# All-chunk attention: the order of squares and query copy on ScalarE, and of two value projections on TensorE

### What is the reference?

```python
def _L0_xattn_ref(v, k, q, wq, bq, wk, bk, wv, bv, wo, bo):
    qh = _split_heads(q @ wq + bq, B)
    kh = _split_heads(k @ wk + bk, B)
    vh = _split_heads(v @ wv + bv, B)
    logits = jnp.einsum('bhqd,bhkd->bhqk', qh, kh) / jnp.sqrt(jnp.float32(DEPTH))
    weights = jax.nn.softmax(logits, axis=-1)
    attn = jnp.einsum('bhqk,bhkd->bhqd', weights, vh)
    concat = attn.transpose(0, 2, 1, 3).reshape(B, S, D_MODEL)
    return concat @ wo + bo
...
x = _layernorm(x + _L0_attn_ref(x, ...), axis=-1)
x = _layernorm(x + _L0_xattn_ref(ctx_1024, ctx_1024, x, ...), axis=-1)
x = _layernorm(x + _L0_ffn_ref(x, ...), axis=-1)
```

### Which lines change?

On ScalarE the squares of chunk `n - 1` are taken ahead of the copy of the queries of chunk `n + 2`, at the last pair of chunk `n`. On TensorE, at the second pair, the first half of the values of chunk `n + 1` is projected (into `z1`) ahead of the second half of the values of chunk `n` (into `z0`), whose projection waits until the logarithm of the variance has been read out of `z0`. No instruction is added or removed.

```diff
@@ PE: beside @@
                     if n == 0 and inside(n, 1):
                         pe.wait_ge(k_copied, n + 2)
                         keys.project_q(pe, g, z1[:], n + 1)
+                if pr == 1:
+                    if inside(n, 1):
+                        pe.wait_ge(q_copied, 2 * n + 4)
+                        keys.project_v(pe, z1, 0, 1 - u)
                 if pr == V_AT:
                     if inside(n, -1) and norm.has(n - 2):
                         pe.wait_ge(norm.logvar_ready, norm.count(n - 2))
                     keys.project_v(pe, z0, 1, u)
-                if pr == 1:
-                    if inside(n, 1):
-                        pe.wait_ge(q_copied, 2 * n + 4)
-                        keys.project_v(pe, z1, 0, 1 - u)
@@ ACT: beside @@
-                if pr == 3 and inside(n, 2):
-                    copy_q(n + 2, u)
                 if pr == 3 and norm.has(n - 1):
                     norm.square(act, n - 1)
                     if n == LAST:
                         norm.root(act, n - 1)
+                if pr == 3 and inside(n, 2):
+                    copy_q(n + 2, u)
```

### Where does the old version spend its time?

One profiled execution on the slowest core, in us unless ns is written; L12 is line 12 of the kernel. 1 busy time (PEld: TensorE's weight loads), 2 busy tenths in 40 slices (PEclk: granted clock), 3 DMA queues, 4 the chain that ended last, 5 costly groups with the idle time before them and its releaser, 6 DMA issues. The chain is left out here.

```text
span 640.4 us, 11188 instructions; the slowest of 8 cores (631.6 to 640.4 us)
## 1 busy us (share of the span) xinstructions
PE 578.3 (90%) x4508; PEld 404.1 (63%) x4508; DVE 394.5 (62%) x710; ACT 332.7 (52%) x563; POOL 195.3 (30%) x165
## 2 busy tenths in 40 slices
PE   5899999977899899989899999798899997988997
PEld 2677777745667666767656564465468873555774
DVE  1655555688677677766157874899957723424454
ACT  3277677844677767675355616300024514555755
POOL 1345678650001000000015524122362103441653
PEclk9999999999999999999899999999989999889999
DMA  8900000002111211120000005000000000200000
GB/s 215 312 25 2 1 1 0 1 10 50 31 34 39 50 30 36 37 33 1 1 2 1 1 2 198 1 1 0 1 3 2 3 3 4 83 1 0 1 1 17
DMA packets 23091, 19.74 MB, mean 31 GB/s; under 512 B 18368, under 2 KB 20160, under 8 KB 22144
## 3 DMA queue, kind: packets, MB, share of 16 engines
q1 hardware_dynamic: 23040, 19.03, 11.6%
HBM read 15.09 MB, written 0.26 MB: 24 GB/s over the span
## 5 line engine op out<-in xcount | busy, mean ns | idle before, releaser
L985 ACT ACTIVATE s_E<-s_E 128x1024 f32<-128x1024 f32 x36 | 38.1, 1059 | 69.6 <-DVE s_E L1056 69.6
L849 PE MATMUL s_s_ps<-s_Kbd,s_Qbd 128*128 128x512 f32 x216 | 60.4, 415 | 8.3 <-DVE s_E L1056 8.3
L1054 DVE TENSOR_REDUCE s_top<-s_s_ps 128x16 f32<-128x1024 f32 x36 | 44.1, 1224 | 37.2 <-PE s_s_ps L849 25.3
L1298 POOL TENSOR_TENSOR s_h<-s_u,s_a 128x512 f32<-128x512 f32 x16 | 20.2, 1282 | 144.3 <-ACT s_u L1267 144.3
L849 PEld LDWEIGHTS s_s_ps<-s_Kbd,s_Qbd 128*128 128x128 f32 x216 | 38.7, 192 | 17.2 <-issue 9.4
L876 PEld LDWEIGHTS s_o_ps<-s_Vbd,s_PT 128*64 128x64 f32 x1152 | 36.5, 138 | 19.1 <-ACT s_PT L1017 14.7
L1056 DVE TENSOR_TENSOR s_E<-s_s_ps,s_top 128x1024 f32<-128x1024 f32 x36 | 44.1, 1225 | 1.2
L876 PE MATMUL s_o_ps<-s_Vbd,s_PT 128*64 128x18 f32 x1152 | 40.1, 212 | 4.0 <-ACT s_PT L1017 4.0
L1017 ACT COPY s_PT<-s_t_ps 128x512 f32<-128x512 f32 x72 | 38.4, 586 | 7.3 <-PE s_t_ps L863 6.9
L2371 ACT ACTIVATE s_share<-s_E 128x128 f32<-128x128 f32 (+7 forms) x8 | 5.5, 693 | 66.3 <-DVE s_E L2499 66.3
L863 PE MATMUL s_t_ps<-ident,s_E 128*128 128x128 f32 x288 | 39.0, 279 | 0.0
(11 more groups left out here) (485 smaller groups left out, 1466.5 us busy)
## 6 DMA issues: line engine op xcount, KB each, us to landing
s_Kbd<-s_K SPq DMA_DIRECT2D x112, 32.0 KB
s_C<-in_ctxT SPq DMA_DIRECT2D x9, 256.0 KB, 2.9
others<-in_xT SPq DMA_DIRECT2D x1, 1792.0 KB, 14.1
s_raw_experts<-in_s_gate SPq DMA_DIRECT2D x1, 1280.0 KB, 8.0
s_raw_experts<-in_s_up SPq DMA_DIRECT2D x1, 1280.0 KB, 11.4
s_raw_experts<-in_s_down SPq DMA_DIRECT2D x1, 1280.0 KB, 5.6
s_w_down<-in_s_down SPq DMA_DIRECT2D x1, 1024.0 KB, 11.1
s_raw_experts<-in_s_gate SPq DMA_DIRECT2D x1, 1024.0 KB, 12.7
```

The source lines that it names most:

```text
L849: mm = pe.matmul(s_ps[:, b], Qbd[u][:, q, at], Kbd[:, u, k, at], start=(q == 0), stop=(q == k == 1 and not masked))
L985: act.activation(E[:, pr % 2], E[:, pr % 2], ACT.Exp, scale=DH ** -0.5).then_inc(exp_ready, 1)
L1054: dve.tensor_reduce(top[:, e], s, AX_X, ALU.max).then_inc(top_ready, 1)
```

### How long did it take before?

| | before |
|---|---|
| median, lowest, highest of 3 runs | 655.55, 642.72, 675.76 us |
| profiled execution | 642.21 us, span of its slowest core 640.4 us |
| spans of the 8 cores | 631.6 to 640.4 us |
| mean granted TensorE clock, by core | 0.986 to 0.996 |
| busy share of the span: PE, DVE, ACT, POOL | 90%, 62%, 52%, 30% |
| scores (L849), mean of one matmul | 415 ns, 6 a pair |
| maximum (L1054), difference (L1056), mean | 1224 ns, 1225 ns |
| exponential (L985), transposed copy (L1017), mean | 1059 ns, 586 ns |
| L985's idle time, released by the difference | 69.6 us of ACT, 36 times |
| start of the query copy (L669) in three successive chunks | 232.18, 253.19, 274.19 us |

### What happened to the run time?

The kernel now needs 0.98% more time.

| | before | after |
|---|---|---|
| median of all runs, 7 each | 639.82 us | 646.47 us |
| lowest, highest | 638.77, 675.76 us | 644.14, 648.74 us |
| profiled execution | 642.21 us | 646.47 us |
| mean granted TensorE clock, by core | 0.986 to 0.996 | 0.976 to 0.988 |
| PE waiting for the transposed copy (L876 <- L1017), matmuls, whole span | 4.0 us | 11.7 us |

The ratio of after to before is 1.0098, with a 95% interval of 1.0067 to 1.0129: 6.3 us slower. Of the three runs known ahead of the prediction two had been disturbed (655.55 and 675.76 us), which is why the median of before now stands at 639.82 us.

What follows compares the result with a forecast made beforehand. The prediction took a loop of PE, DVE and ACT, 21.0 us per chunk with no engine full, as the bound; 3.8 us on the profiled 642.2 us made 646, and it stated 647 us, range 642 to 660.

Steps and rivals of the forecast that it cites:

- ACT's swap gains nothing: At a chunk's boundary, the variance's 1.17 us idle goes, but PE waits a step later for the transposed copy: gain nothing.
- the rival: ACT and DVE have hidden slack, the variance's wait comes back in full: 7 us off, 635 us; no separate chance given.
- It costs 0.63 us a chunk, by way of DVE: Queries copied 0.63 us later delay DVE's low part, maximum and difference, then ACT's exponential; the loop grows about 0.6 us.
- The term of the sum, 3.8 us: Chunks 0 to 5 copy queries at the boundary: 6 x 0.63 = 3.8 us slower, hardly 0.6%.
- PE's swap is worth 0: The other value projection fills PE's 0.27 us wait for the logarithm, but PE then waits for the transposed copy: worth 0.
- The base: Profiled 642.2 us, to which the sum was added; earlier runs scattered up to 675.8 us with a median of 655.55.

### Why was the prediction wrong where it was, and right where it was?

**The main cause.** The change is 6.3 us slower (ratio 1.0098, interval 1.0067 to 1.0129) for two reasons of like size. First, ACT starts the query copy 0.52 us later in each of six chunks, and DVE, which takes its instructions in order, makes the copy's low part ahead of the next maximum; so maximum, difference, exponential and everything behind them slide. A chunk takes 21.53 instead of 21.01 us, from one chunk's squares to the next's. From ACT's work on the last pair of chunk 0 to the squares of chunk 6 it is 128.67 us with ACT's swap alone and 125.88 us before, 2.8 us more, both on cores without a clock fall: 0.52 us in each of five chunks and 0.2 us at the sixth.

Second, both swaps together make TensorE's granted clock fall now and then: 15 of 48 chunk intervals (six on each of eight cores) in one execution and 13 in another were 0.6 to 1.6 us too long, against none before, and the clock's mean was 0.92 or 0.93 in each of these and 1.00 in all others. That is 2.3 us on a mean core and 3.5 us on each of the two slowest. So the stage grew by 5.1 us on the mean core and by 6.3 us on those two. That the latter equals the 6.3 us of the timed runs is in part chance, since the slowest core of before, at 640.4 us against 631.6 us for its fastest, lost time elsewhere; when both kernels were timed on one chip, the mean of the cores' spans went from 636.6 to 642.5 us, and of these 5.9 us some 0.8 us is not accounted for.

**"ACT's swap gains nothing": right.** The prediction held that TensorE's matmuls for the variance would no longer wait, and that the wait would come back one step later; the rival, that it would be gained in full (7 us off), did not happen. The variance's wait for the squares (1.17 us) went, and the next weighing waited 1.14 us for the transposed copy, which comes behind both ACT operations in either order.

**"It costs 0.63 us a chunk, by way of DVE": right in mechanism, somewhat large.** With this swap alone the chunk grew by 0.52 us. The squares last 0.61 us, but ACT starts its next instruction 0.52 us after their start; the start of the next one, and not the duration, is what pushes. The term of the sum, 3.8 us, measured 2.8 us on the trace; the timed runs gave 4.0 us with an interval of 2.6 to 5.4. That the path runs through DVE is shown: with the low part moved behind the maximum, and ACT's order left as changed, a chunk took 20.68 us and the kernel was even faster than before (ratio 0.9975, interval 0.9955 to 0.9996). How much of that gain the move would bring with ACT's old order was not run. The Trainium skill's page "TensorE: Matmul & The Clock Gate" calls ScalarE's, VectorE's and GpSimd's queues strictly first in, first out (opening table, the row on the engine queue depth). The trace agrees: the scores were done at 235.36 us and DVE's maximum started at 237.23, behind the low part.

**"PE's swap is worth 0": the step of the mechanism that failed.** The prediction held that projecting the other values first only fills a wait for the logarithm, ahead of a wait that ends no sooner. By itself it is worth 0 (ratio 1.0016, interval 0.9995 to 1.0037, a chunk of 21.01 us). Beside ACT's swap it is not: 15 and 13 clock falls in the two executions with both swaps, 1 with ACT's alone, none with PE's alone. It fills the wait for the logarithm, so that PE's pause is no longer split (0.58 and 0.35 us with ACT's swap alone) but stands in one piece ahead of the second weighing of a chunk (0.80 us), one pair behind another pause of 1.14 us. PE's granted clock then drops to the lower of its two levels for a while: eight transposes took 1.59 us instead of 1.09 and six score matmuls 2.83 instead of 1.64. The prediction had counted PE's idle time only as time waited and had no term for what it does to the clock. With matmuls on constants, whose result nothing uses, put into both pauses the loop was as slow (21.53 us) but no interval was long, and the ratio was 1.0047 (1.0019 to 1.0075); with the second pause alone filled, 6 of 48 had a clock fall and the ratio was 1.0053 (1.0033 to 1.0072). Both lie clear of the repeat of the changed kernel (1.0110, 1.0080 to 1.0139) and overlap a little with its first measurement (1.0067 to 1.0129); the stronger proof is the count of falls.

**The base: the step that turned the stated number the wrong way.** The prediction's sum was 3.8 us slower, added to the profiled 642.2 us, but its 647 us stands below the 655.55 us given as the time before. As stated it was a gain of over 1%, and what was measured is a loss of 1%. The median of all seven runs of before is 639.8 us. The argument pointed the right way and the stated number the wrong one: the forecast should have named the base it was added to and said slower outright. That 647 comes so close to the 646.47 measured is luck: the base was 2.4 us too high and the loss 2.5 us too small.

**What stays open.** Why the pauses tip the clock in this arrangement is not resolved: with PE's swap alone there are pauses of 1.16 and 0.80 us in a chunk too, and no fall. The difference seen is the place of the first pause, which is there ahead of the variance instead of behind it. Which chunk of which core falls was not found to follow a pattern.

### What carries over to other kernels?

Before an instruction is put ahead of another on one engine, look at what a third engine does with the one that is pushed back: here ACT's reorder gained PE nothing, and cost 0.5 us a chunk because DVE had the pushed result in front of the work on the loop. Work moved into a wait gains nothing if a later wait ends at the same time; it merges pauses, and merged pauses of TensorE can cost its clock, here 2.3 us on a mean core. Where a move is worth making, the consumer in the way is often the better thing to move: here DVE's low part, put into DVE's own idle time, turned the loss of 6.3 us into a gain of 1.6 us.

### What did the runs show of the hardware?

- TensorE's granted clock fell with pauses of only 1.14 and 0.80 us, in a stage where PE was busy 2.72 and 3.07 of 4 us just before. One fall made a chunk 0.6 to 1.6 us longer.
- As much idle time in other places brought hardly any falls: pauses of 1.15, 0.58 and 0.35 us in a chunk with ACT's swap alone, 1 fall in 48 intervals, and 1.16 and 0.80 us with PE's swap alone, none, against 15 and 13 with both swaps (1.14 and 0.80 us).
- Four and two matmuls on constants, put into those two pauses, removed all these falls; where there was no pause they cost 0.86 us (17.38 instead of 16.52 us).
- ACT started an instruction 0.52 us after the start of one that lasted 0.61 us (234.45, 234.97): back-to-back instructions overlap in the records, and a sum of durations overstates a push.
